# First attention of the hybrid block: another order of its projections, transposes and vector work inside the pipelined step

**Profiler page.** The page is one execution under the profiler, slowest core; times in us unless marked ns, Lnnn a source line. Parts: engine busy times, 40 slices in busy tenths (PEclk is TensorE's granted clock), DMA queues, the critical chain, the costliest instruction groups (busy, mean ns, idle before and its releaser), DMA issues. The chain is left out here.

```text
span 4258.3 us, 74353 instructions
## 1 busy us (share of the span) xinstructions
PE 3772.8 (89%) x25994; PEld 3213.9 (75%) x25994; DVE 2591.2 (61%) x5742; ACT 1503.8 (35%) x4512; POOL 1033.7 (24%) x1679
## 2 busy tenths in 40 slices
PE   6999999998377999999799999978788499997885
PEld 5888888887363999999389999967555389996554
DVE  6777777776778555555855555576543455556532
ACT  3434444443545222222522222244222244443221
POOL 1111111110020333333033333311037400000275
PEclk9999999999698999999899999989999799999998
DMA  2000000000101011111111111010359500001597
GB/s 63 9 10 10 10 10 9 10 5 1 59 3 56 23 34 34 34 34 34 45 36 35 34 34 34 24 41 11 124 159 257 143 1 1 1 1 61 172 249 171
DMA packets 148717, 221.90 MB, mean 52 GB/s; under 512 B 26153, under 2 KB 102633, under 8 KB 147706
## 3 DMA queue, kind: packets, MB, share of 16 engines
q1 hardware_dynamic: 123322, 174.72, 12.9%
q0 software_dynamic: 25152, 44.06, 5.3%
HBM read 182.22 MB, written 36.50 MB: 51 GB/s over the span
## 5 line engine op out<-in xcount | busy, mean ns | idle before, releaser
L1623 PE MATMUL ssm_pBC<-ssm_x_inner_high,ssm_w_bc_high 128*128 128x256 f32 x2304 | 683.7, 297 | 12.9 <-DVE ssm_w_bc_low L1786 12.9
L1623 PE MATMUL ssm_pBC<-ssm_x_inner_low,ssm_w_bc_high 128*128 128x256 f32 x2304 | 640.4, 278 | 0.0
L1623 PE MATMUL ssm_pBC<-ssm_x_inner_high,ssm_w_bc_low 128*128 128x256 f32 x2304 | 639.2, 277 | 0.0
L1623 PEld LDWEIGHTS ssm_pBC<-ssm_x_inner_high,ssm_w_bc_high 128*128 128x128 f32 x2304 | 435.3, 189 | 21.0 <-issue 9.8
L1623 PEld LDWEIGHTS ssm_pBC<-ssm_x_inner_low,ssm_w_bc_high 128*128 128x128 f32 x2304 | 436.2, 189 | 2.4
L1623 PEld LDWEIGHTS ssm_pBC<-ssm_x_inner_high,ssm_w_bc_low 128*128 128x128 f32 x2304 | 434.8, 189 | 0.0
L902 POOL TENSOR_TENSOR attn_a_oss_eps<-attn_a_oss,attn_a_eps_o 128x4 f32<-128x4 f32 x64 | 13.4, 209 | 874.1 <-ACT attn_a_on L807 874.1
L2472 POOL DMA_INDIRECT x_rows<-moe_exp_out,moe_token_of_slot x128 | 203.1, 1586 | 69.9 <-issue 33.5
L2463 POOL DMA_INDIRECT moe_exp_xe<-xn_rows,moe_token_of_slot x128 | 133.5, 1043 | 235.9 <-POOLq L102 197.5
L2499 PE MATMUL moe_exp_H<-moe_w,moe_exp_xeT 128*128 128x352 f32 x512 | 182.1, 480 | 1.1 <-issue 1.1
L1753 ACT ACTIVATE ssm_q<-ssm_q 128x4 f32<-128x4 f32 x96 | 19.8, 206 | 437.0 <-POOL ssm_q L1596 437.0
(11 more groups left out here) (528 smaller groups left out, 11688.9 us busy)
## 6 DMA issues: line engine op xcount, KB each, us to landing
moe_w<-in_w13T SPq DMA_DIRECT2D x128, 352.0 KB, 4.2
ssm_w_bc<-in_xw_bc SPq DMA_DIRECT2D x52, 640.0 KB, 5.1
moe_w<-in_w2T SPq DMA_DIRECT2D x128, 192.0 KB, 5.0
attn_a_w_stage<-in_w_qkvg SPq DMA_DIRECT2D x56, 128.0 KB, 2.1
ssm_w_bc<-in_xw_bc SPq DMA_DIRECT2D x26, 256.0 KB, 5.7
xn_rows<-moe_first_xn SPq DMA_DIRECT2D x2, 2560.0 KB, 9.7
x_rows<-all_x SPq DMA_DIRECT2D x2, 2048.0 KB, 9.1
x_rows<-moe_first_shared_kept SPq DMA_DIRECT2D x8, 512.0 KB, 2.8
```

Of the source, the lines that this page charges most:

```text
L1623: last = mm(pBC[q][:, h, :], ws[w_part][:, k, h, :], xm[x_part][:, k, ds((m % HB) * SEQ, SEQ)], start=(k + h + w_part + x_part == 0), stop ...
```

**Starting point.**

- median of 3 runs: 4260.29 us (4259.52 to 4262.27)
- profiled execution: 4260.11 us, span 4258.3 us
- TensorE busy (PE): 3772.8 us, 89%
- its weight loads (PEld): 3213.9 us, 75%
- VectorE (DVE): 2591.2 us, 61%
- ScalarE (ACT): 1503.8 us, 35%
- GpSimd (POOL): 1033.7 us, 24%
- this stage: about the first 1050 us
- 100 to 900 us: PE / DVE busy in each 100 us: 96.5 to 99.6 / 72.9 to 77.9 us
- 100 to 900 us: granted clock of TensorE: 0.97 to 1.00 of full speed

**Computes.**

```python
hs = layernorm(x)                                  # B, T, D = 8, 256, 256
q = rope(hs @ Wq.T);  k = rope(hs @ Wk.T);  v = hs @ Wv.T;  g = hs @ Wg.T
s = clip(hs @ Ws1.T @ Ws2.T + bs2, -32, 32)        # 64 slots of each head
es = exp(s);  enz = exp(-cumlogsumexp(s, axis=time))
A = where(mask, q @ k.T * DK ** -0.5, 0)
ok = enz * (A @ es)
qv = softmax(ok, axis=-1)
W2 = where(mask, (qv * enz) @ es.T, 0)
o = W2 @ v
o_g = o * rsqrt(mean(o * o) + EPS) * g_norm_weight * (g * sigmoid(g))
x = x + o_g @ Wo.T
```

**Change tried.** On TensorE, project_k moves directly behind project_q, turn_o ahead of the scores, turn_es behind them, and ok behind project_vg(0) and project_out. On VectorE, gate_o stands behind q's two rope products, k's products ahead of low_ogT and mask_scores, add ahead of ok, mask_w2 ahead of qv_, and the reciprocal (enz_) with gate(1) at the end of the step. On ScalarE, keep_ogT comes before keep_esT. The semaphore waits on the shared bank follow the new order.

```diff
--- before.py
+++ after.py
@@ -548,6 +548,7 @@
                 def turn_es():
                     pe.wait_ge(es_ready, m + 1)
                     wait(pe, qvT_kept, n)
+                    wait(pe, ogT_low, n - 1)
                     wait(pe, y_added, n - 2)
                     for t in range(TPB):
                         last = tr(T[:, t * P:(t + 1) * P], es[m % 2][:, t].rearrange("p u m -> p (u m)"), g.ident[:])
@@ -614,10 +615,8 @@
                 def turn_o():
                     pe.wait_ge(og_ready, n - 1)
                     wait(pe, y_added, n - 2)
-                    if front:
-                        pe.wait_ge(esT_kept, m + 1)
-                    else:
-                        pe.wait_ge(qvT_kept, min(n, rounds))
+                    pe.wait_ge(esT_kept, min(m, rounds))
+                    pe.wait_ge(qvT_kept, min(n, rounds))
                     for u in two:
                         for t in range(TPB):
                             i = u * TPB + t
@@ -626,6 +625,8 @@
 
                 def project_out():
                     pe.wait_ge(ogT_low, n - 1)
+                    if front:
+                        pe.wait_ge(esT_kept, m + 1)
                     pair = (n - 2) // BATCH
                     pe.wait_ge(wo_low, pair + 1)
                     for u in two:
@@ -639,19 +640,18 @@
                 if front:
                     slots()
                     project_q()
+                    project_k()
+                if last_:
+                    turn_o()
                 if mid:
                     scores()
                 if front:
                     turn_es()
-                    project_k()
-                if last_:
-                    turn_o()
-                if mid:
-                    ok()
-                if front:
                     project_vg(0)
                 if last_:
                     project_out()
+                if mid:
+                    ok()
                 if front:
                     sum_slots()
                 if late:
@@ -753,31 +753,32 @@
 
                 if front:
                     clip()
+                    q_parts = rope_parts(0, Q, q_out)
                 if last_:
                     gate_o()
+                if front:
+                    k_parts = rope_parts(1, K, k_out)
+                if last_:
+                    low_ogT()
                 if mid:
                     mask_scores()
                 if front:
-                    rope_sum(0, qT, rope_parts(0, Q, q_out), q_roped)
+                    rope_sum(0, qT, q_parts, q_roped)
+                    gate(0)
+                    rope_sum(1, kT, k_parts, k_roped)
                 if last_:
-                    low_ogT()
+                    add()
                 if mid:
                     ok()
-                if front:
-                    k_parts = rope_parts(1, K, k_out)
-                    gate(0)
+                if late:
+                    mask_w2()
                 if mid:
                     qv_()
-                if last_:
-                    add()
-                if late:
-                    mask_w2()
                 if late and (n - 1) % BATCH == 0:
                     split_wo((n - 1) // BATCH)
                 if front:
                     enz_()
                     gate(1)
-                    rope_sum(1, kT, k_parts, k_roped)
                 if front and 0 <= m and m + 2 < BATCH:
                     split_x(m + 2)
 
@@ -859,10 +860,10 @@
                     exp_slots()
                 if last_:
                     scale_o()
+                if last_:
+                    keep_ogT()
                 if front:
                     keep_esT()
-                if last_:
-                    keep_ogT()
                 if late and (n - 1) % BATCH == 0:
                     split_wo((n - 1) // BATCH)
                 if front:
```

**Predicted.** TensorE was taken to set the end: 1.25 us of new waits less 0.1 us, 1.15 us over 62 steps, makes 71 us, less some 3 us: 4260 + 68 = 4328 us. Predicted 4325 us, range 4290 to 4350.

**After the run.** Slower: a run takes 2.3% more time than it did.

The changed kernel takes 4357.71 us (median of four, 4356.27 to 4364.88) against 4261.28 us; the ratio is 1.0229 with a 95% interval of 1.0211 to 1.0247. It is 96 us slower.

What follows compares the result with a forecast made beforehand.

Steps and rivals of the forecast that it cites:

- the three named waits: New TensorE waits in each step, at turn_o, weights2 and the slots, forecast at 1.25 us a step together.
- gate_o behind q's two products makes turn_o wait 0.55 us: At turn_o: VectorE needs some 2.0 us from q's end, TensorE has only k's 1.4 us; about 0.55 us of wait.
- Two 256-wide operations behind ok make weights2 wait 0.3 us: At weights2: two VectorE operations of 0.42 us against sum_slots' three matmuls, about 0.75 us; about 0.3 us of wait.
- The reciprocal last makes the slots wait 0.4 us: At the slots: VectorE ends some 3.7 us behind weights2, TensorE wants the bank after 3.2 us; about 0.4 us.
- Small gaps that vanish give back 0.1 us: On TensorE, small gaps such as the output products waiting for w2 vanish, saving about 0.1 us a step.
- If VectorE catches up, about 4250 us: Other side: VectorE in time for turn_o and slots, TensorE never waits, about 4250 us; faster by over 0.2% given 0.07.
- 13 us of VectorE's work in a step of 15: Claim that VectorE works about 13 of a step's 15 us, so its order matters nearly as much as TensorE's.

**Why the prediction was wrong: the mechanism held, the size was too small.**

The change was forecast to slow the kernel from 4260 to 4325 us, with a range up to 4350 us. It took 4357.7 us, 96 us more than before. The direction and the three named waits were right. The step that failed is the sum of what a step of the pipeline loses: 1.25 us for three waits less 0.1 us for gaps that vanish, 1.15 us, where the traces show 1.59 us. That is 0.44 us too little in each of 62 steps, 27 us. The largest mis-sized wait is that of weights2 (w2's scores), 0.3 us forecast and 0.46 us measured.

**The main cause.** The new order gives TensorE three waits for VectorE in each step that the old one did not have or had smaller. From the start of one group of matmuls to the start of the next, k to turn_o grew by 0.64 us, sum_slots to weights2 by 0.46 us, and turn_qv to the next step's slots by 0.49 us; together 1.59 us, as much as the whole step grew (15.07 to 16.66 us), since the other differences, +0.33 and -0.33 us, cancel. Over 62 full steps that is 98.6 us, less 3.5 us at the pair changes. The clock had next to no part in it: it was 0.98 against 0.99 of full speed as granted from 100 to 1000 us, and the six distances in which nothing changed sum to 5.86 us against 5.87 us. The Trainium skill, Perfetto Trace Analysis, under "Optimization Strategy", tells the reader to find the gaps on the engine that binds and the semaphore behind each; the trace here agrees, as three such gaps amount to the loss.

**"gate_o behind q's two products makes turn_o wait 0.55 us": right, the term a little small.** The distance grew by 0.64 us. VectorE starts the first product 0.32 us after the start of q's last matmul, works 1.89 us on the two products and the gating, and turn_o starts 0.06 us after that. With gate_o back ahead of q's products (and low_ogT ahead of k's) the kernel took 4332.9 us, 25 us less, and the wait at turn_o fell from 43.1 to 18.5 us in all. But the prediction took this for the only obstacle. With ok and qv put back as well, the same move won nearly nothing (4327.3 against 4330.1 us), and turn_o still waited 0.64 us: squares, root, scaling and gating of o take longer than turn_qv, the slots, q and k on TensorE. Two squares fewer shortened the step by 0.52 us, to 4287.8 us in all. The move also made a wait of its own: the 0.30 us that it took off the output products came back as 0.32 us ahead of ok, whose masked scores VectorE then makes behind k's products. In the kernel before, the scores, turn_es and k all stood between q and turn_o and hid the chain that scales o.

**"Two 256-wide operations behind ok make weights2 wait 0.3 us": right, but mis-sized; it was 0.46 us.** The prediction set the two operations (0.84 us) against three matmuls (0.75 us), which leaves 0.21 us for handing over. In the trace VectorE starts 0.20 us after the start of those three matmuls, works 0.88 us to 511.06 us, and weights2 starts 0.14 us after that: the two handovers took 0.34 us. With ok ahead of the output projection again, this wait was gone and the kernel took 4333.8 us, 24 us less.

**"The reciprocal last makes the slots wait 0.4 us": right, mis-sized by 0.09 us.** The wait grew by 0.49 us. With the reciprocal cut to one head (1.75 to 0.95 us) the kernel took 4335.8 us, 22 us less, and the distance from turn_qv to the slots was back at 0.31 us. It is not the place of the reciprocal alone: it was behind the mask of w2 before as well. What is new is that qv stands behind that mask too. With ok alone put back the slots waited as long as in the changed kernel (0.81 us from turn_qv to the slots); with ok and qv both put back, and the reciprocal still last, they waited no more than before (0.31 us). That kernel took 4330.1 us, only 4 us less than with ok alone, as most of the time came back: 0.30 us around the output products, which then waited for the masked w2.

**"Small gaps that vanish give back 0.1 us": mis-sized, and two gaps were missed.** They gave back 0.33 us in the step (0.09 us behind q, 0.23 us around the output products, 0.01 us elsewhere). Against it stand two gaps the prediction did not have: 0.15 us behind turn_o and 0.18 us between the scores and turn_es, 0.33 us. That these cancel is luck. Counted against the forecast, the three waits were 0.34 us too small, the new gaps 0.33 us missed, and the savings 0.23 us too small: 0.44 us.

**The gap ahead of turn_es comes from ogT_low.** Both use the bank Y, so turn_es must now wait until VectorE has made the low part of ogT, and it starts 0.26 us after its end in nearly every step. In six steps of the changed kernel and the experiments VectorE ended 0.05 to 0.13 us later than usual behind the scores, and turn_es was later by about as much or more each time. Some 0.11 us of the 0.26 us seems to lie in the wait for y_added that follows in TensorE's list: the first full step has none, and there turn_es starts 0.14 to 0.15 us behind ogT_low in all seven kernels.

**"If VectorE catches up, about 4250 us": did not happen.** VectorE has idle time in the changed kernel, but in places that TensorE's results fix: it idles for ok's result (24.1 us in all) and for w2's scores (66.4 us), where it idled for neither before. The prediction's figure of 13 us of VectorE's work in a step of 15 is a sum of durations, which overlap; it is busy 679.3 us of 900 us in the kernel before, 11.4 us of a step. No term of the sum rests on it.

**What stays open.** The 0.15 us between turn_o and the scores is not the price of turn_o's wait: where turn_o did not wait, the scores still came 0.53 us behind its start, 0.09 us more than ok did before, after 0.17 us in which the weight loads waited for nothing that the profile shows. In the kernel before the scores stood behind q, and there the distance was 0.09 us longer than it is with k behind q. So these 0.09 us seem to move with the scores; what makes them was not tested. No kernel was run with k directly behind q and turn_o further back, so what the place of k alone is worth is not known; all kernels that kept k and turn_o side by side stayed slower than the kernel before.

**What to carry to other kernels.**

In a pipelined step, reorder one engine's list only after writing down, for each handover, the other engine's chain from result to release, with about 0.1 us for each release (0.06 and 0.14 us here) and some 0.3 us from the start of the last matmul of a group to the start of the operation that reads it (0.32 us here, for q). A wait that is gone in the trace (o was scaled here long before TensorE asked) may only be hidden by work standing in between: moving that work away brings it back. And waits in series are not simply additive when taken away: the three single repairs (gating and ogT's low part sooner, ok sooner, half of the reciprocal) won 25, 24 and 22 us, but gating, ok and qv put back together won only 30 us, as the chain that scales o and a wait for the masked scores took over.

**What the runs showed of the hardware.**

The reciprocal is dear: 1751 ns for 128x256 and 950 ns for 128x128, both read from PSUM, so 6.3 ns for each further element of a partition. A product of two operands on 32 bits grows far less: okz's 256 elements took 425 ns and w2's mask of 768, which also reads PSUM, 958 ns, 1.0 ns for each further element. The Trainium skill, VectorE: DVE Perf Modes, under "First, the fixed hardware budget", says that the divide is iterative, with a repeat count of 8; the trace agrees that it costs a multiple, about six times.

A wait on TensorE cost little beyond itself here. The slots waited 0.49 us longer in the changed kernel and q still started 0.64 us behind them, as before; weights2 waited 0.46 us longer and the next projection still started 0.85 us behind it. Behind turn_o the scores started 0.59 us after it where it had waited and 0.53 us where it had not.

A second wait in TensorE's list seems to cost some 0.11 us even when it was satisfied long before. Between the wait for ogT_low and the transposes of es stands one for y_added, whose addition was done some 12 us earlier, and the transposes start 0.26 us after ogT_low's end. In the first full step, which has no wait for y_added, they start 0.15 us after it. No kernel was run that differs in this alone.
